# First expert stage: the second layer's bias added by GpSimd from rows spread by transfers, not by products on TensorE

## The diff under test

The gated bias row of each batch is computed in one product, out of coefT (the gates by expert and batch) and the 8 bias rows, and copied to SBUF by ScalarE (ub_sb, 64 batches by 128). A transfer stores it in a buffer of device memory, and four transfers read it back so that every token's partition has the row of its batch for each of its tiles: 2 MB in all, into buffers (feat_hi, feat_lo) that are not in use before the last stage. GpSimd adds them to x_sb, one addition for each of the 8 groups, ahead of VectorE's own addition, which now waits for it. The bias product and GpSimd's spreading of the gates are gone, and the first hidden-layer product also waits for ScalarE's copy.

```diff
@@ -217,9 +217,11 @@
         coef = sb("coef", [B, E])
         coefT = sb("coefT", [E, B])
         cspr = sb("cspr", [P, CH0 * B])
+        up_bias = nc.dram_tensor("up_bias", (2, TILES * C), F32, kind="Internal").ap()
+        ub_sb = sb("ub_sb", [B, C])
+        ub_rows = [feat_hi[:, 0:TILES * C // 2].bitcast(F32), feat_lo[:, TILES * C // 2:TILES * C].bitcast(F32)]
         lgt = bigf
         hr = [bigf[s].rearrange("p (c n) -> p c n", c=CH0) for s in range(2)]
-        ctok = [flat[0][s][0:E, 0:GW] for s in range(2)]
 
         ctxT_s = pairs("ctxT_s", [CC, 2 * M])
         kT4 = pairs("kT4", [P, 2 * M])
@@ -260,7 +262,8 @@
         c_normed, c_turned, c_z = sem("c_normed"), sem("c_turned"), sem("c_z")
         c_zsum, c_route, c_logits, c_exp, c_coef = sem("c_zsum"), sem("c_route"), sem("c_logits"), sem("c_exp"), sem("c_coef")
         c_coefT, c_spread, c_spread_s = sem("c_coefT"), sem("c_spread"), sem("c_spread_s")
-        c_tok, c_h, c_relu, c_hm, c_y, c_upd = sem("c_tok"), sem("c_h"), sem("c_relu"), sem("c_hm"), sem("c_y"), sem("c_upd")
+        c_ub, c_ub_out, c_ub_in, c_xb = sem("c_ub"), sem("c_ub_out"), sem("c_ub_in"), sem("c_xb")
+        c_ub_sb, c_h, c_relu, c_hm, c_y, c_upd = sem("c_ub_sb"), sem("c_h"), sem("c_relu"), sem("c_hm"), sem("c_y"), sem("c_upd")
 
         d_ctx, d_normed, d_turned, d_xT, d_proj, d_qk = (two("d_ctx"), sem("d_normed"), sem("d_turned"), sem("d_xT"),
                                                          sem("d_proj"), sem("d_qk"))
@@ -385,6 +388,15 @@
             for dst, src in later:
                 sp.dma_start(dst, src).then_inc(loaded_later, 16)
 
+            sp.wait_ge(c_ub_sb, 1)
+            sp.dma_start(up_bias.rearrange("h (t c) -> t h c", c=C), ub_sb[:, :]).then_inc(c_ub_out, 16)
+            sp.wait_ge(c_ub_out, 16)
+            for i in range(2):
+                for h in range(2):
+                    sp.dma_start(ub_rows[i][h * S:(h + 1) * S, :],
+                                 up_bias[h:h + 1, i * TILES * C // 2:(i + 1) * TILES * C // 2].to_broadcast(
+                                     [S, TILES * C // 2])).then_inc(c_ub_in, 16)
+
             for s in range(2):
                 sp.dma_start(ctxT_s[s][:, :], ctxT[:, s * 2 * M:(s + 1) * 2 * M]).then_inc(d_ctx[s], 16)
             with sp.Fori(1, TILES // 2) as t:
@@ -466,14 +478,10 @@
             pool.wait_ge(c_route, 1)
             nc.gpsimd.tensor_tensor(rt[:, 1:2], rt[:, 0:1], neg_half[:, 0:1], ALU.pow).then_inc(c_exp, 1)
             pool.wait_ge(c_spread_s, 1)
-            with pool.Fori(0, GROUP_TURNS) as t:
-                for s in range(2):
-                    g = 2 * t + s
-
-
-                    pool.wait_ge(c_h, 2 * CH0 * t + s + 1)
-                    nc.gpsimd.tensor_copy(ctok[s].rearrange("p (b q) -> p b q", q=S),
-                                          spread(coefT[:, bass.ds(g * 2 * G, 2 * G)], S)).then_inc(c_tok, 1)
+            pool.wait_ge(c_ub_in, 16 * 4)
+            for g in range(GROUPS):
+                half, at = 2 * g // GROUPS, g % (GROUPS // 2) * GW
+                nc.gpsimd.tensor_tensor(xt(g * G, G), xt(g * G, G), ub_rows[half][:, at:at + GW], ALU.add).then_inc(c_xb, 1)
 
             power_early(2)
             power_last(2)
@@ -606,6 +614,8 @@
             run_groups(act, act_z_slot)
             act.wait_ge(c_route, 2)
             nc.scalar.activation(ex[:, :], lg2[:, :], EXP, accum_out=rt64[:, 2:3]).then_inc(c_exp, 1)
+            act.wait_ge(c_ub, 1)
+            nc.scalar.activation(ub_sb[:, :], quad[0:B, 0, 0:C], ID).then_inc(c_ub_sb, 1)
             with act.Fori(0, GROUP_TURNS) as t:
                 for c in range(CH0):
                     for s in range(2):
@@ -942,6 +952,7 @@
                 for s in range(2):
                     g = 2 * t + s
                     dve.wait_ge(c_y, 2 * t + s + 1)
+                    dve.wait_ge(c_xb, 2 * t + s + 1)
                     v.tensor_tensor(xt(g * G, G), wide[s][:, 0, :], xt(g * G, G), ADD).then_inc(c_upd, 1)
                 for s in range(2):
                     g = 2 * t + s
@@ -1259,7 +1270,9 @@
             for c in range(CH0):
                 ins = mm(bank[1][0][:, c * B:(c + 1) * B], esel_sb[:, c * P:(c + 1) * P], coefT[:, :], start=True, stop=True)
             ins.then_inc(c_spread, 1)
+            mm(quad[0:B, 0, 0:C], coefT[:, :], bup2[:, :], start=True, stop=True).then_inc(c_ub, 1)
             pe.wait_ge(c_spread_s, 1)
+            pe.wait_ge(c_ub_sb, 1)
             with pe.Fori(0, GROUP_TURNS) as t:
                 for c in range(CH0):
                     for s in range(2):
@@ -1269,12 +1282,10 @@
                            start=True, stop=True).then_inc(c_h, 1)
                 for s in range(2):
                     pe.wait_ge(c_hm, 2 * (CH0 * t + CH0 - 1) + s + 1)
-                    pe.wait_ge(c_tok, 2 * t + s + 1)
                     for j in range(G):
                         y = wide[s][:, 0, j * C:(j + 1) * C]
                         for c in range(CH0):
-                            mm(y, hr[s][:, c, j * P:(j + 1) * P], wup2[:, c, :], start=(c == 0), stop=False)
-                        ins = mm(y, ctok[s][:, j * P:(j + 1) * P], bup2[:, :], start=False, stop=True)
+                            ins = mm(y, hr[s][:, c, j * P:(j + 1) * P], wup2[:, c, :], start=(c == 0), stop=(c == CH0 - 1))
                     ins.then_inc(c_y, 1)
```

## The computation

```python
def _L0_ffn_ref(x, ...):
    ...
    probs = jax.nn.softmax(z_bn @ Wr + br, axis=-1)
    idx = jnp.argmax(probs, axis=-1)
    gate = jnp.take_along_axis(probs, idx[:, None], axis=1)[:, 0]
    h = jax.nn.relu(jnp.einsum('bsd,bdh->bsh', z, W_down[idx]) + b_down[idx][:, None, :])
    y = jnp.einsum('bsh,bhd->bsd', h, W_up[idx]) + b_up[idx][:, None, :]
    return y * gate[:, None, None]
```

## The kernel as it stood

| what | value |
|---|---|
| time, median of 3 runs | 1216.06 us (1214.65 to 1221.69) |
| the profiled execution: its own time, its span | 1220.82 us, 1218.8 us |
| granted TensorE clock, mean over the span | 0.935 |
| busy share: PE, PEld, DVE, ACT, POOL | 90%, 76%, 66%, 42%, 29% |
| chain that ended last: PE, issue, DVE, POOL | 63%, 15%, 13%, 6% |

### Profiler output for the unedited kernel

The page is one execution under the profiler, slowest core; times in us unless marked ns, Lnnn a source line. Parts: engine busy times, 40 slices in busy tenths (PEclk is TensorE's granted clock), DMA queues, the critical chain, the costliest instruction groups (busy, mean ns, idle before and its releaser), DMA issues.

```text
span 1218.8 us, 41426 instructions
## 1 busy us (share of the span) xinstructions
PE 1101.1 (90%) x16741; PEld 929.1 (76%) x16741; DVE 803.8 (66%) x1909; ACT 509.5 (42%) x1275; POOL 349.9 (29%) x490
## 2 busy tenths in 40 slices
PE   2699999787799789999999999999779999999998
PEld 1477777565466678888888899998668888888887
DVE  6779998588534378888886666665555555555555
ACT  1366665343323145544545455554323333333332
POOL 3656667331001333333344344444000000000000
PEclk9699998697699899999999999998659999999999
DMA  9000000000000000000000000000000000000000
GB/s 343 3 2 0 0 0 1 1 1 2 0 1 0 4 16 13 13 16 13 13 16 4 2 0 0 0 0 3 2 0 1 9 9 9 0 9 9 9 9 9
DMA packets 9364, 16.41 MB, mean 13 GB/s; under 512 B 2074, under 2 KB 6606, under 8 KB 8920
## 3 DMA queue, kind: packets, MB, share of 16 engines
q1 hardware_dynamic: 9304, 15.56, 3.7%
HBM read 13.46 MB, written 2.10 MB: 13 GB/s over the span
## 4 chain that ended last, share of the span: by engine, by line
PE 63%; issue 15%; DVE 13%; POOL 6%; ACT 1%; POOLq 1%; DMA 0%; DVEq 0%; SPq 0%; ACTq 0%
PE quad L1430 9%; PE bank L1320 6%; PE bank L1421 5%; PE bank L1335 5%; PE bank L1423 5%; PE bank L1422 5%; PE quad L1276 3%; PE quad L1300 3%; PE quad L1179 2%; PE bank L1268 2%; DVE big L811 2%; POOL rstd L411 1%; PE bank L1151 1%; PE quad L1182 1%; PE bank L1377 1%
## 5 line engine op out<-in xcount | busy, mean ns | idle before, releaser
L1058 DVE SCALAR_TENSOR_TENSOR probsT<-bank,cols_sb,probsT 128x512 f32<-128x512 f32 x128 | 96.2, 751 | 140.9 <-ACT probsT L695 140.9
L981 DVE TENSOR_REDUCE sm<-quad 128x8 f32<-128x1024 f32 (+1 forms) x128 | 117.2, 958 | 104.3 <-PE quad L1300 104.2
L695 ACT ACTIVATE probsT<-bank,cols_sb 128x512 f32<-128x512 f32 x128 | 88.0, 687 | 199.5 <-PE bank L1423 199.5
L625 ACT ACTIVATE probsT<-bank 128x512 f32<-128x512 f32 (+1 forms) x256 | 154.2, 603 | 21.2 <-PE bank L1335 21.0
L1335 PE MATMUL bank<-id_sb,big 128*128 128x128 f32 (+1 forms) x1024 | 157.5, 278 | 0.0
L1430 PEld LDWEIGHTS quad<-wdown,probsT 128*128 128x128 f32 x1024 | 134.2, 191 | 11.4 <-DVE probsT L1058 0.9
L515 POOL TENSOR_TENSOR qm<-xT,hm 128x512 f32<-128x512 f32 x64 | 66.5, 1040 | 250.0 <-ACT xT L645 135.5
L1430 PE MATMUL quad<-wdown,probsT 128*128 128x128 f32 x1024 | 135.0, 275 | 0.7 <-DVE probsT L1058 0.7
L1335 PEld LDWEIGHTS bank<-id_sb,big 128*128 128x128 f32 (+1 forms) x1024 | 122.1, 143 | 0.5 <-issue 0.3
L973 DVE TENSOR_TENSOR big<-quad,sm 128x1024 f32<-128x1024 f32 (+1 forms) x128 | 116.5, 952 | 0.0
L1421 PE MATMUL bank<-feat_hi,w_hi 128*128 (+1 forms) x256 | 113.1, 442 | 0.3 <-DVE rl_all L1018 0.3
(11 more groups left out here) (227 smaller groups left out, 2125.8 us busy)
## 6 DMA issues: line engine op xcount, KB each, us to landing
ctx_sb<-in_ctx SPq DMA_DIRECT2D x4, 768.0 KB, 8.0
ctxT_s<-in_ctxT SPq DMA_DIRECT2D x32, 96.0 KB, 1.9
x_sb<-in_x SPq DMA_DIRECT2D x4, 512.0 KB, 6.6
out<-x_sb SPq DMA_DIRECT2D x8, 256.0 KB, 2.0
wgu<-in_w_gate SPq DMA_DIRECT2D x1, 1024.0 KB
wgu<-in_w_up SPq DMA_DIRECT2D x1, 1024.0 KB
wdown<-in_w_down SPq DMA_DIRECT2D x1, 1024.0 KB
wqkv<-in_w_qkv SPq DMA_DIRECT2D x3, 192.0 KB
```

The source lines that it names most:

```text
L625: nc.scalar.activation(pT[(c - 1) % 2][0:keys, r * 512:(r + 1) * 512], T_ps[r % 2][0:keys, :], EXP).then_inc(d_pTs, 1)
L695: nc.scalar.activation(sg[k % 2], bank[k % 2][0][:, :], ACT.Silu, bias=col(GATE_B + k)).then_inc(f_silu, 1)
L981: v.tensor_reduce(top, scores, AX_X, MAX).then_inc(d_nmx, 1)
L1058: v.scalar_tensor_tensor(hf[k % 2], bank[k % 2][1][:, :], col(UP_B + k), sg[k % 2], ADD, MUL).then_inc(f_h, 1)
```

## Timing with the edit

Run time went down by 1.0%.

| | before | changed |
|---|---|---|
| time, median | 1216.92 us (6 runs, 1214.65 to 1221.69) | 1205.78 us (6 runs, 1201.74 to 1206.85) |
| ratio, 95% interval | | 0.9899 (0.9878 to 0.992) |
| the profiled execution: its own time, its span | 1220.82, 1218.8 us | 1202.04, 1200.3 us |
| granted TensorE clock, mean | 0.935 | 0.941 |
| TensorE busy | 1101.1 us | 1074.3 us |

A forecast was written before the change was run, and what follows sets the result against it. It took TensorE's chain of second-layer and bias products to bound the first expert stage. Sum: 1216.1 - 13.1 + 0.5 = 1203.5 us; predicted 1203.7 us, 1199.5 to 1209 in 8 of 10 cases.

The forecast's parts named there:

- That TensorE bounds the stage: First expert stage: the chain of waits runs through TensorE's second-layer and bias products without a gap, next turn's first layer following at once.
- That VectorE had room: First expert stage: VectorE is not the limit, having sat idle 43.2 us in front of its eight residual additions.
- The price of a bias product: Second layer, 32 tiles: each removed bias product stands on the chain with 0.41 us, 13.1 us together; 15.5 us upper bound.
- GpSimd's later additions: First expert stage: adds take 1.04 us each; those after the second run ahead of their use, with no cost counted.
- The entry: Before the first layer: one small product and ScalarE's copy of it add about 0.5 us to the chain.
- The transfers: Off the chain: store 2 us, four 512 KB transfers about 6 more, landing near 331 us, some 7 us of slack.
- The rest: Rest of the kernel: should only move earlier; the granted clock in later stages may move it by a few microseconds.

## Looking back

### Why the prediction was right in the time and wrong in three of its terms

**The main cause.** The changed kernel is faster (ratio 0.9899, 0.9878 to 0.992) because TensorE bounds this stage and lost 32 bias products whose 8 rows stood among products of 128 rows. A turn's second layer fell from 12.09 to 7.41 us with the same 64 other records (the 64 are 32 products, each of which stands as two records). With the products kept but padded to 128 rows by zeros it took 9.20 us, and the kernel ran in 1203.76 us, ratio 0.9903 (0.9874 to 0.9933): of the 4.68 us, 2.89 came from the shape and 1.79 from having one product fewer a tile. The page "TensorEngine Tiling (Array Packing)" of the Trainium skill, section Key Properties, says that changing the tiling mode drains TensorE; the padded run fits that rule if an 8-row product counts as another mode, which no run here shows by itself.

**That TensorE bounds the stage: right. That VectorE had room: right for its additions only.** The chain ran through TensorE before and after. A turn that nothing disturbed, from one second layer's start to the next, fell from 19.90 to 15.03 us, 4.87 us: the 4.68 of the second layer and 0.19 in the hidden layer behind it. TensorE's product records are busy 27 us less. The second turn of the changed kernel gave part of it back, as told below.

**The price of a bias product, 0.41 us read from the chain and so 13.1 us for 32: the step that failed.** Its own row ended where the next product began, but the products before it also stood longer: a tile's eight records took 1.09 us between bias products of 8 rows and 0.89 us between padded ones. The price was (12.09 - 7.41) / 8 = 0.585 us a tile, 18.7 us in all, not 13.1. Of it 0.22 us, (9.20 - 7.41) / 8, was the product and 0.36 us its 8 rows. Without bias products and without anything in their place the stage took 62.5 and 62.4 us against 82.8 and 81.7: 18.7 us for the products, 0.6 for the hidden layers behind them (three times 0.19), and in the first pair of profiles 1.2 us for the clock in the hidden layer at its head.

**GpSimd's later additions "run ahead of their use" and so cost nothing: also wrong.** They ran ahead into VectorE's multiplications. Eight of those took 7.2 us in the second turn (8.1 in a second profile) and TensorE waited 2.7 us (3.6) for them, where it waited 0.8 in the kernel before. With the additions of the second to fourth turns held back until the multiplications of their turn were done, the eight took 0.69 us each again, the wait was 0.8 us, and the stage fell from 65.6 to 63.3 us, 1.9 of it by this wait. In the second profile 1.4 us more were lost, as the products behind the 3.6 us of waiting ran for 3.4 us at the lower of the two clock levels (granted 0.50). The page "SBUF — State Buffer" of the Trainium skill, section Who interferes with whom, has VectorE instructions with two SBUF inputs contend with GpSimd's reads. The trace agrees on which ones: the multiplications, both inputs in SBUF, slowed from 0.69 us to a mean of 0.97 and single ones to 1.75, while the residual addition with one input in PSUM kept its 0.69 us as GpSimd ran.

**The entry, 0.5 us: right.** From the first product of the gates' spreading to the first hidden-layer product it was 2.68 us before and 3.25 after, 0.6 us more.

**The transfers: later than forecast, and not harmless.** The rows were to land near 331 us in the times of the kernel before, 10.6 us after its first hidden-layer product. GpSimd's first addition began 13.9 us after that product (330.12 - 316.23) and 14.2 us after the store was issued. The store took 1.9 us as forecast; the second pair of 512 KB transfers took 9.5 us to land. The forecast compared the landing with the need for the second addition only. The first was needed at about 330.6 us, when its group's products were done, and VectorE came to its residual addition at 331.62, 1.0 us late. That by itself cost TensorE nothing: with GpSimd's later additions held back the residual addition was as late, and TensorE was on time. But the late start is what put the additions beside the multiplications. At their spacing of 1.23 us the eight take 9.9 us; from the forecast's landing they would have been done at about 336.7, ahead of the second turn's multiplications at 337.20 (an estimate, no run had the rows earlier). In the second profile the first addition began 1.1 us later against the second layer, and TensorE's wait grew by 0.9. A GpSimd addition took 1.27 us, not 1.04.

**The rest "should only move earlier": wrong by about 3 us.** Behind the stage two profiles of the changed kernel took 818.5 and 817.7 us, two of the kernel before 815.6 and 814.7. So the sum is: stage 66.1 - 82.2 = -16.2 (means of two profiles), entry +0.6, behind +2.9, together -12.7 us. The ratio 0.9899 gives -12.3, the forecast was -12.6. In the stage the products and the hidden layers behind them gave -19.3, TensorE's longer waits for VectorE +2.5 (5.4 and 6.3 us in the two profiles against 3.3 before), and the clock most of the remaining 0.6. That the total came out is luck: the forecast took 6.2 us too little for the products, and put at nothing what gave back 6.0 us in other places. The place of the 2.9 us is not settled. The time at the lower clock level behind the stage was nearly the same, 66.0 and 65.6 us in the changed kernel against 66.8 and 63.5, so its amount is not the reason; untouched TensorE products wait for issue a little longer (8.1 and 6.8 us against 5.9 and 6.5).

### What to carry to other kernels

Price a small product in a stream of large ones by the spacing of the stream with and without it, never by its own row. If it must stay, try giving it the rows of its neighbours by zeros: a few changed lines here bought the same time as a round trip through device memory and eight GpSimd additions. Work moved to GpSimd that reads SBUF should be released where VectorE has no two-input SBUF work; where it falls otherwise depends on when its data happen to land. And two profiles of one execution each can differ by some microseconds in code that no one touched (3.3 us ahead of the stage in two profiles of the kernel before), so split the span before subtracting.

### What the runs showed of the hardware that was not expected

- An 8-row product of 128 columns between 128-row products costs 0.585 us a tile, of which 0.22 us is the product itself; its weight load takes no longer than the others (182 against 192 ns), so the loss is not in the length of the load.
- Broadcast reads of the same rows (64 partitions, 8 KB each) landed in 5.9 us (first pair) and 9.5 us (second pair of four issued within 2 us) for 512 KB each, beside 6.6 us for an ordinary load of that size.
- VectorE and GpSimd slowed each other: single multiplications took 1.75 us for 0.69, and single additions 1.72 for 1.27. An addition that began at 337.46 us took until 339.18, and the multiplication that began beside it at 337.98 took until 339.73. The mean of 0.97 us over eight multiplications hides this.
- The granted clock fell at other places from execution to execution: in the stretch from 200 to 220 us it was 0.84 in one profile and 1.00 in another. The time ahead of the stage was 316.2 to 321.3 us in eight profiles, which the mean clock there does not order (0.91 with 320.6 us, 0.87 with 318.0).
- TensorE's wait for issue in one untouched group of products was 5.9 to 6.8 us in the kernels that kept the bias products and 6.8 to 10.8 us in those without them.
